# Layer 0's rows spread over two batches' tile loops, and the scaled rows moved from ScalarE to GpSimd

### What does this kernel compute?

```
def layer0(h, W, U, w_scale):                  # h = relu(layernorm(x))
    K = 0.5 * (W + W.T) * sigmoid(U @ U.T)
    d = rsqrt(max(K.sum(-1), 1e-12))
    return w_scale * einsum('bnm,bmc->bnc', K * d[:, :, None] * d[:, None, :], h)

def layer1(h, adj, W, a):
    h = h @ W;  lh = leaky_relu(h, 0.2)
    e = (lh @ a[:64])[:, :, None] + (lh @ a[64:])[:, None, :]
    dj = 0.8 * adj + 0.2 * e
    att = softmax(where(dj > 0, dj, -1e12), axis=1)
    return relu(att @ h)

x = x + layer0(relu(layernorm(x)), adj, U, w_scale)
out = x + layer1(relu(layernorm(x)), adj, W, a)
```

### What does the change do?

The row slots of layer 0 are cut in two. Slots 1 to 6 of batch b+2 ("early") now run in step b beside tiles 10 to 15, slots 7 to 17 of batch b+1 ("late") beside tiles 1 to 7, and the path of batch b+1 starts at tile 8 rather than 12. The first batches' early rows go into the start of the program. The gate products and pair sums of batch b+2 move ahead accordingly, `x_norm` gets a second buffer, and the layer norm of the input runs one batch further ahead (b+3). The path's buffers lie in the ends of the transposed rows' buffers that early rows leave free.

GpSimd scales the rows (with the relu), right after the power of the same row; ScalarE did. ScalarE now moves the variance and the edge columns out of PSUM (`var_out`, `columns_out`); VectorE read them there, and GpSimd adds the variance's epsilon. The edge columns take 8 matmuls for 16, the degree rows get `w_scale` on ScalarE, and the four source rows are moved out in two parts around a `weigh`.

```diff
-ROWS_AT = {1: [1, 2], 2: [3, 4], 3: [5, 6], 4: [7, 8], 5: [9], 6: [10, 11], 7: [12], 8: [13],
-           9: [14, 15], 10: [16], 11: [17]}
-SUM_IN = {r: UNITS_OF[r + 1] for r in range(UNIT - 1, TILES - 1)} | {2: [11, 12], 3: [13, 14], 4: [15]}
-SUMS_AHEAD_AT = {10: [0], 11: [1], 12: [2, 3], 13: [4], 14: [5, 6], 15: [7, 8]}
-J_RESID, J_CENTER, J_HIDDEN, J_SRC, J_NEXT = 12, 13, 14, 15, 14
+EARLY_ROWS = 6
+CHAIN = {"hidden": 2, "var": 1, "columns": 1, "source": 4, "nodes": 2}
+EARLY_ORDER = ["hidden", "var", 1, 2, "columns", 3, 4, 5, 6, "source", "nodes"]
+ROWS_AT = {1: [7, 8], 2: [9], 3: [10, 11], 4: [12], 5: [13, 14], 6: [15], 7: [16, 17]}
+NEXT_AT = {10: [1, 2], 11: [3], 12: [4], 13: [5], 15: [6]}
+GATE_NEXT_AT = {8: [0], 9: [1], 10: [2], 11: [3], 12: [4], 14: [5]}
+GATE_NEXT_END = [6, 7]
+SUM_IN = {r: UNITS_OF[r + 1] for r in range(UNIT - 1, TILES - 1)}
+SUMS_NEXT_AT = {7: [0], 8: [1, 2], 9: [3, 4], 10: [5, 6], 11: [7, 8], 12: [9, 10], 13: [11], 14: [12, 13], 15: [14]}
+J_RESID, J_CENTER, J_HIDDEN, J_COLUMNS, J_STD, J_EDGE, J_NEXT = 8, 9, 10, 11, 11, 13, 13
+        def rows_of(b, j):
+            return ([(b + 1, r) for r in ROWS_AT.get(j, []) if b + 1 < BATCH]
+                    + [(b + 2, r) for r in NEXT_AT.get(j, []) if b + 2 < BATCH])
...
+            def scale_row(b, r):                      # GpSimd
+                if r == 0:
+                    pool.wait_ge(s_norm, b + 1)
+                pool.wait_ge(s_deg, TILES * b + r + 1)
+                if r >= 2:
+                    pool.wait_ge(s_mm0, TILES * b + r - 1)
+                nc.gpsimd.tensor_scalar(scaled[r % 2][:, :], x_norms[b % 2][:, r * CH:(r + 1) * CH],
+                                        deg_inv[:, r:r + 1], 0.0, ALU.mult, ALU.max).then_inc(s_scaled, 1)
             def row(b, r, units):
                 if r >= 2:
                     invert_degree(b, r - 2)
+                    scale_row(b, r - 2)
                 for n in units:
                     sum_unit(b, n)
...
-                nc.scalar.activation(scaled[r % 2][:, :], x_norm[:, r * CH:(r + 1) * CH], ACT.Relu,
-                                     scale=deg_inv[:, r:r + 1]).then_inc(s_scaled, 1)
```

More of the change, by code:

```diff
@@ L57 @@
 LEFT_ROW = LEFT_AT[-1]
-LONE_T, ACTIV_T, SQ_T, LEAKY_T, LN_SQ = 0, ROW, 2 * ROW, 3 * ROW, 4 * ROW
-DROW_T = LEFT_AT[1]
-assert LN_SQ + ROW <= LEFT_ROW
+EARLY_ROWS = 6
+FREE_AT = [LEFT_AT[n] + blocks * P - ROW for n, blocks in enumerate(LEFT_MAX)]
+assert all(LEFT_AT[r % LEFTS] + r * P <= FREE_AT[r % LEFTS] for r in range(EARLY_ROWS + 1))
+ACTIV_T, LEAKY_T, SQ_T = FREE_AT
+DROW_T, LN_SQ, LONE_T = LEAKY_T, LEAKY_T, SQ_T
 TURNS = [-(-r // 4) for r in range(TILES)]
@@ L97, with work_turns @@
-C_COLS = C_VAR + 2
-def work_base(b):
-    return W_GATES + W_STEP * b
+CHAIN = {"hidden": 2, "var": 1, "columns": 1, "source": 4, "nodes": 2}
+EARLY_ORDER = ["hidden", "var", 1, 2, "columns", 3, 4, 5, 6, "source", "nodes"]
+FIRST_ORDER = ["hidden", "var", 1, 2, "columns", "source", "nodes", 3, 4, 5, 6]
+def work_turns():
+    at, k = {}, W_GATES
+    for n in range(BATCH + 1):
+        for e in (FIRST_ORDER if n == 1 else EARLY_ORDER) + [*range(EARLY_ROWS + 1, TILES), "degrees"]:
+            b = n - 1 if e in CHAIN else n
+            if 0 <= b < BATCH:
+                at[b, e] = k
+                k += CHAIN.get(e, 2) if isinstance(e, str) else TURNS[e]
+    return at
@@ new lines, with turned_by @@
+WORK_AT = work_turns()
+assert all(WORK_AT[b, e] % 2 == 0 for b in range(BATCH) for e in ("hidden", "degrees"))
+def turned_by(b, r):
+    return WORK_AT[b, r] + TURNS[r]
+ROWS_AT = {1: [7, 8], 2: [9], 3: [10, 11], 4: [12], 5: [13, 14], 6: [15], 7: [16, 17]}
[4 more added lines that the diff above has]
+SUMS_NEXT_AT = {7: [0], 8: [1, 2], 9: [3, 4], 10: [5, 6], 11: [7, 8], 12: [9, 10], 13: [11], 14: [12, 13], 15: [14]}
@@ L118, in gnn_program @@
         src_row = sb("src_row", NODES)
-        x_norm = sb("x_norm", ROW)
+        x_norms = [sb(f"x_norm{i}", ROW) for i in range(2)]
         x1 = [sb("x1", ROW)[:, :], src_row[:, ROW:NODES]]
@@ L154, in gnn_program @@
         s_adjt = [sem(f"adjt_loaded{i}") for i in range(ADJT_SLOTS)]
-        s_x = sem("x_loaded")
+        s_x = [sem(f"x_loaded{i}") for i in range(2)]
         s_stored = sem("out_stored")
@@ L301, in _ @@
             load_xt(1)
-            load_x(1)
-            load_pairs_behind(1, range(len(UNITS_OF[0]), AHEAD), False)
+            load_pairs_behind(1, range(len(UNITS_OF[0]), 6), False)
+            load_x(2)
+            load_pairs_behind(1, range(6, AHEAD), False)
             for b in range(BATCH - 2):
@@ L383, in step @@
                 for j in range(1, TILES):
[L384 to L387, removed]
+                    for n, r in rows_of(b, j):
+                        row(n, r, SUM_IN.get(r, []))
+                    if l0 and j == J_STD:
                         invert_std(b + 1)
                     if more:
-                        for n in SUMS_AHEAD_AT.get(j, []):
+                        for n in SUMS_NEXT_AT.get(j, []):
                             sum_unit(b + 2, n)
+                    if j == J_NEXT + 1 and b + 3 < BATCH:
+                        center(b + 3)
                 lone(b)
                 if more:
[L394 to L397, removed]
+                    for n in SUMS_NEXT_END:
+                        sum_unit(b + 2, n)
+                if b + 3 < BATCH:
+                    normalize(b + 3)
             nc.gpsimd.memset(minus_half[:, :], -0.5).then_inc(s_const, 1)
@@ L412, in _ @@
             invert_std(0)
[L413 to L418, removed]
+            row(1, 2, UNITS_OF[2])
+            for r in range(3, EARLY_ROWS + 1):
+                row(1, r, UNITS_OF[r])
+                if r == 4:
+                    center(2)
+            normalize(2)
+            sum_row(1, EARLY_ROWS + 1)
             for b in range(BATCH - 2):
@@ L450, in degree, with gate_row @@
                 nc.vector.tensor_scalar(deg[:, r:r + 1], deg[:, r:r + 1], 1e-12, None, ALU.max).then_inc(s_degc, 1)
[L452 to L455, removed]
+            def gate_row(b, r):
+                for n in UNITS_OF[r]:
+                    k_unit(b, n)
             def mean(n):
-                dve.wait_ge(s_x, 16 * (n + 1))
-                nc.vector.tensor_reduce(ln_mean[:, :], tch(x_norm[:, :]), AX_X, ALU.add).then_inc(s_lsum, 1)
+                dve.wait_ge(s_x[n % 2], 16 * (n // 2 + 1))
+                nc.vector.tensor_reduce(ln_mean[:, :], tch(x_norms[n % 2][:, :]), AX_X, ALU.add).then_inc(s_lsum, 1)
                 dve.wait_ge(s_lsum, n + 1)
@@ L560, in step @@
                 for j in range(1, TILES):
-                    rows = ROWS_AT.get(j, []) if l0 else []
-                    ended = [r - 2 for r in rows]
+                    rows = rows_of(b, j)
                     if j >= 2:
                         invert(b, j - 2)
-                    if rows and ended[0] >= 0:
-                        degree(b + 1, ended[0])
+                    if rows and rows[0][1] >= 2:
+                        degree(rows[0][0], rows[0][1] - 2)
                     logits(b, j)
-                    if rows[1:] and ended[1] >= 0:
-                        degree(b + 1, ended[1])
+                    for n, r in rows[1:]:
+                        if r >= 2:
+                            degree(n, r - 2)
                     shifts(b, j)
@@ L572, in step @@
                         residual(b + 1)
[L573 to L576, removed]
+                    if l0 and j == J_EDGE:
+                        columns(b + 1)
+                        edges(b + 1)
                     if j == TILES - 1:
                         flags(b)
[L579 to L582, removed]
-                    if l0 and j == J_SRC:
-                        columns(b + 1)
+                    for n, r in rows:
+                        if UNIT <= r < TILES:
+                            gate_row(n, r)
+                    if more:
+                        for r in GATE_NEXT_AT.get(j, []):
+                            gate_row(b + 2, r)
+                    if j == J_NEXT and b + 3 < BATCH:
+                        mean(b + 3)
                     total(b, j - 1)
@@ L599, in step @@
                 if more:
-                    variance(b + 2)
-                    make_k(b + 2, [1])
+                    for r in GATE_NEXT_END:
+                        gate_row(b + 2, r)
+                if b + 3 < BATCH:
+                    variance(b + 3)
             nc.vector.memset(src_row[:, :], 0.0).then_inc(s_zero, 1)
@@ L622, in _ @@
             hidden_out(0)
-            variance(1)
-            make_k(1, [1])
+            for r in range(3, EARLY_ROWS + 1):
+                gate_row(1, r - 1)
+                degree(1, r - 2)
+                if r == 3:
+                    mean(2)
+            variance(2)
+            gate_row(1, EARLY_ROWS)
+            gate_row(1, EARLY_ROWS + 1)
             for b in range(BATCH - 2):
@@ L633, in left_row @@
```

(73 more changed lines are left out.)

210 lines of the change are left out of this document (111 added, 99 removed).

### What did one profiled run look like?

One profiled execution on the slowest core, in us unless ns is written; L12 is line 12 of the kernel. 1 busy time (PEld: TensorE's weight loads), 2 busy tenths in 40 slices (PEclk: granted clock), 3 DMA queues, 4 the chain that ended last, 5 costly groups with the idle time before them and its releaser, 6 DMA issues.

```text
span 1145.7 us, 13926 instructions
## 1 busy us (share of the span) xinstructions
PE 904.7 (79%) x4432; PEld 442.1 (39%) x4432; DVE 737.8 (64%) x1666; ACT 797.9 (70%) x1330; POOL 640.5 (56%) x397
## 2 busy tenths in 40 slices
PE   7798589884997859984998848979599867988556
PEld 3344534351443524442443614435144433445111
DVE  3732596639857397558866398663985568762663
ACT  5344369963899349973799438994499736995796
POOL 5974875557645586557755675465764567512001
PEclk9899689987998779977899679997799777997887
DMA  6866868775878767785687757886577856643563
GB/s 232 282 207 247 299 229 287 297 302 188 305 279 321 277 219 265 262 336 214 250 318 288 283 184 287 295 318 256 216 268 265 317 237 239 235 168 126 203 227 122
DMA packets 49786, 290.72 MB, mean 254 GB/s; under 512 B 5536, under 2 KB 7584, under 8 KB 23072
## 3 DMA queue, kind: packets, MB, share of 16 engines
q1 hardware_dynamic: 49712, 289.83, 68.5%
HBM read 285.61 MB, written 4.19 MB: 253 GB/s over the span
## 4 chain that ended last, share of the span: by engine, by line
PE 34%; ACT 23%; DVE 16%; issue 12%; POOL 9%; DMA 5%; ACTq 0%; DVEq 0%; SPq 0%; POOLq 0%
PE acc L916 12%; ACT left L646 7%; PE acc L822 7%; ACT adjt L709 7%; ACT adjt L717 6%; DVE k_rows L436 6%; POOL k_rows L332 5%; PE work L886 4%; DMA adjt<-adj_t 4%; DVE adjt L520 3%; PE work L896 3%; PE work L800 3%; POOL deg_inv L341 2%; PE work L874 2%; DVE adjt L522 1%
## 5 line engine op out<-in xcount | busy, mean ns | idle before, releaser
L332 POOL TENSOR_TENSOR k_rows<-pair 128x1024 f32<-128x1024 f32 (+1 forms) x192 | 372.1, 1945 | 86.6 <-DMA pair<-adj_pairs 66.2
L916 PE MATMUL acc<-adjt,weighed 128*64 128x512 f32 x1024 | 285.7, 683 | 64.7 <-ACT weighed L727 63.3
L709 ACT ACTIVATE adjt<-adjt,edge 128x2048 f32<-128x2048 f32 x128 | 256.2, 2002 | 20.1 <-DVE low_b L522 13.6
L341 POOL TENSOR_TENSOR deg_inv<-deg,minus_half 128x1 f32<-128x1 f32 x128 | 151.6, 1184 | 206.1 <-DVE deg L450 205.3
L436 DVE CUSTOM_DVE_ANT_0 k_rows<-k_rows,gate 128x1024 f32<-128x1024 f32 (+1 forms) x192 | 233.6, 1253 | 44.4 <-POOL k_rows L332 44.4
L717 ACT ACTIVATE adjt<-adjt,shift 128x2048 f32<-128x2048 f32 x128 | 256.1, 2001 | 0.1
L520 DVE CUSTOM_DVE_ANT_0 adjt<-adjt,src_row 128x1024 f32<-128x1024 f32 x128 | 190.8, 1491 | 90.0 <-ACT exps L699 61.6
L822 PE MATMUL acc<-k_rows,scaled 128*64 128x512 f32 (+3 forms) x640 | 190.0, 604 | 59.1 <-ACT scaled L656 59.1
L800 PE MATMUL work<-cst,k_rows 128*128 128x128 f32 x960 | 150.3, 290 | 45.4 <-DVE deg_part L436 25.8
L646 ACT ACTIVATE left<-work 128x512 f32<-128x512 f32 (+3 forms) x288 | 149.0, 527 | 48.9 <-PE work L800 32.1
L800 PEld LDWEIGHTS work<-cst,k_rows 128*128 128x128 f32 x960 | 106.0, 145 | 184.1 <-issue 121.8
(11 more groups left out here) (70 smaller groups left out, 801.0 us busy)
## 6 DMA issues: line engine op xcount, KB each, us to landing
adjt<-adj_t SPq DMA_DIRECT2D x128, 1024.0 KB, 5.7
pair<-adj_pairs SPq DMA_DIRECT2D x80, 1024.0 KB, 6.2
pair<-adj_pairs SPq DMA_DIRECT2D x16, 896.0 KB, 5.1
pair<-adj_pairs SPq DMA_DIRECT2D x16, 768.0 KB, 5.9
pair<-adj_pairs SPq DMA_DIRECT2D x16, 640.0 KB, 4.1
pair<-adj_pairs SPq DMA_DIRECT2D x16, 512.0 KB, 4.0
pair<-adj_pairs SPq DMA_DIRECT2D x16, 384.0 KB, 5.2
x_norm<-x_rows SPq DMA_DIRECT2D x8, 512.0 KB, 10.9
```

The source lines that it names most:

```text
L332: nc.gpsimd.tensor_tensor(k_rows[:, at:at + w], p[:, 0:w], p[:, w:2 * w], ALU.add).then_inc(s_sum, 1)
L341: nc.gpsimd.tensor_tensor(deg_inv[:, r:r + 1], deg[:, r:r + 1], minus_half[:, r:r + 1], ALU.pow).then_inc(s_deg, 1)
L709: nc.scalar.activation(a, a, ACT.Prelu, bias=edge[:, j:j + 1], scale=-1.0, alpha=STEEP).then_inc(s_steep, 1)
L916: m = pe.matmul(chunk_of(acc1, q), weighed[j % 2][:, :], adjt[j % ADJT_SLOTS][:, q * CHUNK:(q + 1) * CHUNK], start=(j == 0), stop=False)
```

### How fast was the old version?

| what | value |
|---|---|
| median of three runs | 1151.69 us (1146.95 to 1153.85) |
| profiled execution, its span | 1147.48 us, 1145.7 us |
| TensorE matmul busy | 904.7 us, 79% |
| ScalarE busy | 797.9 us, 70% |
| VectorE busy | 737.8 us, 64% |
| GpSimd busy | 640.5 us, 56% |
| memory traffic | 290.72 MB, mean 254 GB/s |
| mean granted TensorE clock | 0.868 |

### What was predicted before the run?

The prediction took TensorE to bound the steps, with gaps to fill in the path. Six full steps gave 75 us, the seventh some 10 more, the start cost about 10: 75 off 1152, so 1077 us, range 1030 to 1125.

### What happened to the run time?

The edit cost 3.8% of the run time.

The changed kernel takes 1193.99 us (median of four runs, 1190.67 to 1197.35) against 1150.29 us of the kernel before beside it: a ratio of 1.038, with a 95% interval from 1.0334 to 1.0425. It is slower by 3.8%; the forecast was a faster kernel, 1077 us with a range of 1030 to 1125.

The account below looks back on a forecast made before the run.

Parts of the forecast that it names:

- TensorE bounds the steps, and half of its 26 us of idle time in a step comes back: Steady steps: of TensorE's 26 us idle, half, 12 to 13 us, was expected back, leaving a step near 119 us.
- GpSimd has room for 16 operations of about 318 ns: GpSimd, each step: 16 more operations for scaled rows, each near 318 ns, about 5 us, were expected to fit.
- The path's latencies come to lie under other tiles' work: Path stage: with nine tiles instead of five, its latencies would lie under other tiles' work; no separate size given.
- The early rows at the start cost about 10 us, the seventh step wins some 10: Program start and seventh step: early rows cost about 10 us; the seventh, without early rows behind it, gains some 10.
- The way to the other side: GpSimd queue: scaled rows behind memory-waiting pair sums, TensorE waiting 1 us and more per row; near 1170 us, slower chance 0.09.

### Why was the prediction wrong?

**The main cause.** The forecast was 1077 us: 12 to 13 us off each of six steps, by moving five of sixteen rows beside the path, where TensorE was to have idle time. Measured were 1194 us, and steps longer by 2.9 us on the mean of five. The early rows bring VectorE and GpSimd their pair sums, gate products, powers and scaled rows, and with these in it the path stage is paced by those two engines and not by TensorE. The path stage grew from 48 to 73 us, while the row stage, left with the late rows, shrank from 83 to 63; in the one step whose path has no early rows the time from the first logits of tile 8 on was 55.1 us, where the five steps before it took 77.8 on the mean.

That the two engines bind it is shown by cutting one engine's work at a time. With the pair sums of rows 0 to 7 cut to 128 columns on GpSimd the changed kernel took 0.967 of the kernel before instead of 1.038; with VectorE's gate products cut in the same way 0.969. Both gains lie nearly all in the path stage, which lost 10 to 12 us a step with TensorE's matmuls whole. With 30 matmuls fewer on TensorE in each path stage it took 1.036, which is no change, though TensorE's busy time there fell by only 1.8 us on the mean. In the kernel before the same cut on GpSimd shortened the path stage by 0.8 us, so it was the move that made the two engines the limit there, as far as that cut shows it; VectorE's cut was not made in that kernel.

**TensorE bounds the steps, and half of its 26 us of idle time in a step comes back.** This step of the forecast failed, already for the kernel before. It rested on TensorE's busy time in the row stage, but its share is about as high in the path stage, where the forecast saw the gaps that it meant to fill (66 of 82 us and 40 of 50; cut at the output's sums, 64 of 83 and 42 of 48). With 30 matmuls fewer in the row stage TensorE was busy for 22.5 us less in the whole run, and the kernel before took 0.998 of its time (0.9945 to 1.0015), so its time does not follow TensorE's work. What binds that kernel, beyond that GpSimd's sums are a small part of it (2.6% with them cut), was not settled. After the change TensorE's idle time of a step rose from 25.0 to 30.5 us.

**GpSimd has room for 16 operations of about 318 ns.** Each scaled row took 571 ns on the mean, 9.1 us a step for 5, and with the scaling put back on ScalarE the changed kernel came to 1.029 from 1.038: some 11 us of the loss. The larger error is that GpSimd's busy share (82 of 132 us) was read as room at all. GpSimd and VectorE hold each other up: the gate products, the same in number and size, took 273 us for 234, because more of them now run beside additions, and 206 us once the additions were cut. A product of 896 columns took 3.24 us beside an addition of 1024 columns and 1.08 beside nothing. The Trainium skill says the same on its page "SBUF — State Buffer", in "Who interferes with whom": a VectorE instruction with two inputs in SBUF contends with a GpSimd instruction that reads SBUF; one with at most one SBUF input, outside VectorE's two-port modes, does not. The trace agrees: of the two halves of a tile's logits, the one with both inputs in SBUF took 1215 to 2973 ns, the one whose second input lies in PSUM 1207 to 1219 ns in all 128 cases.

**The path's latencies come to lie under other tiles' work.** The path now passes nine tiles instead of five, and it bought nothing. One reason is that the boundary between two steps kept its own chain: variance on VectorE, power and product of the layer norm on GpSimd, and only then the power and the scaled row that TensorE waits for. From 452.6 to 465.3 us TensorE was busy for 1.75 us. With that layer norm moved into the path stage and the last two gate rows ahead of the output's sum, the kernel came to 1.021, some 20 us back. Its steps were then 132 to 134 us long but for the last of the five (127), about as long as those of the kernel before.

**The early rows at the start cost about 10 us, the seventh step wins some 10.** The first step ended 50.6 us later (264.4 to 315.0) and the seventh was 22.2 shorter. Both signs were right and both sizes too small, and they no longer cancel: the two differ by a net loss of 28 us for a deeper pipeline. Putting rows 3 to 6 into step 0 did not lower it (317.3 us to the end of that step). The two engines account for a part of it: step 0's second tile came 49.8 us later than in the kernel before, 37.4 with GpSimd's pair sums cut and 38.1 with VectorE's products cut. What else the start waits for was not separated.

**The way to the other side.** The forecast named a way to a slower kernel, 1170 us, with GpSimd at its centre, but by another mechanism: TensorE was to wait longer for scaled rows behind pair sums. That wait did not grow (76.5 us before, 73.0 after). What grew is TensorE's wait for gate products (26 to 88 us) and VectorE's wait for the sums (44 to 122). Only when the sums were put ahead of the powers did the foretold wait appear (133 us), and the kernel went to 1.059.

The sum then is +50.6 us for the start (to the end of the first step), +14.5 for the next five steps, -22.2 for the seventh, +0.3 for the last: 43.2 us, where the forecast had -75. The smaller parts of the change, such as the variance and the edge columns on ScalarE, stood in every variant, and what they cost or gave was not measured.

### What carries over to other kernels?

That a stage's busiest engine shows gaps does not mean that it has room for more rows. Count what the moved work asks of every engine, and cut each engine's work in a throwaway kernel to see which cut moves the end, before work is moved about. Look in the trace whether the cut took the time away that it was meant to (here two cuts on TensorE took away less than half). Count VectorE's instructions with two SBUF inputs and GpSimd's as one load, not two, where they run beside each other. A pipeline made one stage deeper pays its fill at the start and can get back less at the end (here 50.6 for 22.2 us); then the steady steps together must shorten by more than the difference.

### What did the runs show of the hardware?

- VectorE and GpSimd hold each other up both ways. The power on 128 x 16 took 2.93 us alone and 4.03 beside one gate product of 1.22 us; the power of one degree, 128 x 1, took from 537 to 1582 ns, with 1.57 us where VectorE worked on the logits. Its mean was 1184 ns, so more than half of a one-column power is, by an estimate from the shortest, waiting.
- On GpSimd a scaled row of 128 x 64 (multiply and maximum, with a per-partition factor) took 503 ns at the least, an addition of two 128 x 64 tiles 317 ns: the cost of one form was no measure for the other.
- With GpSimd's sums cut the path stage reached 363 GB/s at a DMA share of 0.91, and GpSimd's remaining sums waited 161.6 us for memory in the whole run, 36.9 without the cut. So memory may well be the next limit of that stage; no run took memory traffic away.
